# A two-layer conditional kernel on one core: x loaded first, the first weights in halves, six banks for the first products, remainders on GpSimd, another order of all engines' work

## The chip, the cores and the metric

The kernel runs on 1 core of one Trainium2 chip. The metric is the device time of one execution in microseconds (us), lower is better; the median over three runs stands for a kernel. The engines of a core are named as in the profile: PE is TensorE (matmuls; PEld its weight loads), DVE is VectorE, ACT is ScalarE, POOL is GpSimd, SP is SyncE, which here issues DMAs.

## What is computed

Eight rows of tokens x (8 x 256 x 256, the dims in that order: row, token, feature) go through two residual layers. Each row picks its own expert in both.

```python
# layer 0: ALPHA = 2, hidden F = 1024, rank 16 + 16
hidden_i = x @ wi.T + 2 * (x @ common_wi_a.T) @ common_wi_b.T + 2 * (x @ Ea[e0].T) @ Eb[e0].T
hidden_i = relu(hidden_i)
hidden_o = hidden_i @ wo.T + 2 * (hidden_i @ common_wo_a.T) @ common_wo_b.T + expert_lora(hidden_i)
x = x + hidden_o
# layer 1: hidden 1024, 192 shared outputs and 64 of the row's expert
h = gelu(x @ fc1_w.T + fc1_b)
x = x + concat([h @ fc2_w.T + fc2_b, h @ experts_w[e1].T + experts_b[e1]])
```

## The kernel before

Every value is split in two float32r numbers, a rounded one (`_hi`) and the remainder (`_lo`), and each product is three matmuls: hi by hi, hi by lo, lo by hi. ACT makes the rounded part (a copy, relu or gelu), DVE the remainder (a subtraction), PE multiplies. Two rows form a pair; p or q counts the four pairs, b the eight rows.

Per pair there are these units of PE, each written out by hand in the program's order:

- `a_base(p, i)` with `a_experts(p, i)`, i = 0 to 7: stage A, a block of 128 of the 1024 hidden features, six matmuls of 512 columns and two of 256 for the low-rank part. They go to a PSUM bank `a_bank(p, i)` (two banks, for pair 0 four: `ps_a` and `ps_c`). Then `relu` on ACT makes h_hi, `lo_h` on DVE h_lo.
- `unit_low(p)`: the low-rank factor of stage A, eight matmuls of 256 columns, then `round_low` and `lo_low`.
- `fold(b, j)`, j = 0 to 3: the low-rank part of wo, multiplied out for row b's expert, two matmuls of 256 columns into the one bank `ps_w`; then `sum_w` (DVE) adds wo, `round_w` (ACT) and `lo_w` (DVE) split the sum. A fold waits until the `sum_w` before it has read the bank.
- `unit_b(b, j)`: stage B, twelve matmuls of 256 columns with the folded weights; then `sum_x1`, `round_x1`, `lo_x1`.
- `unit_c(q, k)`, k = 0 to 7: stage C, six matmuls of 512 columns; `gelu` on ACT writes g and its rounded part, `lo_g` the remainder.
- `unit_d(q, k)`, a `unit_d0` (three matmuls of 512) and a `unit_d1` (six of 256): stage D; then `out_first`, `out_second` and the stores.

No loop and no scheduler sets the order: each engine's function ends with a list of calls, and semaphores tie the lists together. So an instruction that waits holds up all that stands behind it on its engine. SP issues nearly all loads in its own list; loads of a row's factors read the row's expert number from `idx_sb` first. The factors `b1` (96 x 1024, padded to 128) and `f2` (96 x 1280) are rounded by ACT in place (`round_b1`, `round_f2`), and DVE overwrites 32 partitions with the remainder (`lo_b1`, one subtraction of 32 x 1024; `lo_f2`, one of 32 x 256 and one of 32 x 1024). `f2` has one buffer: `round_f2(b)` waits for `fold(b - 1, 3)`, and `load_f2(b)` for `lo_f2(b - 1)`. GpSimd does nothing but four memsets. `warm_up()`, nine matmuls of zeros, stands last on PE.

Of the kernel before, what the change touches and what calls it, by code (L numbers as in the profile page):

```python
# [5 lines left out]
P = 128  # L6
B, T, D = 8, 256, 256
F = 1024
# [6 lines left out]
NJ = 4  # L15
# [10 lines left out]
def program(nc, x, a1_table, b1_table, f2_table, experts_in, wi, wo, fc1, fc2, bias1, bias2, idx, out):  # L26
# [4 lines left out]
    with ExitStack() as ctx:  # L31
# [53 lines left out]
        in_wi = [sem(f"in_wi{j}") for j in range(NJ)]  # L85
# [13 lines left out]
        a_done, b_done, c_done, d_done = sem("a_done"), sem("b_done"), sem("c_done"), sem("d_done")  # L99

        x_rounded, x_ready = sem("x_rounded"), sem("x_ready")
        wi_rounded, wi_ready = sem("wi_rounded"), sem("wi_ready")
        a1_rounded, a1_ready = sem("a1_rounded"), sem("a1_ready")
        low_rounded, low_ready = sem("low_rounded"), sem("low_ready")
        b1_rounded, b1_ready = sem("b1_rounded"), sem("b1_ready")
# [8 lines left out]
        out_made = sem("out_made")  # L114
# [31 lines left out]
        def _(sp):  # L146
# [72 lines left out]
            def load_expert(q):  # L219
# [71 lines left out]
        def _(pe):  # L291
# [123 lines left out]
            def unit_d1(q, k):  # L415
                if k == 0:
                    pe.wait_ge(expert_ready, 2 * q + 2)
                    if q:

                        pe.wait_ge(out_made, DC * q)  # L420
                for v in range(2):
                    mm = d1_products(q, k, v, ps_d[1][:, v * T:(v + 1) * T], k == v == 0)
                mm.then_inc(d_done, 1)

            def unit_d(q, k):
                unit_d0(q, k)
                unit_d1(q, k)
# [7 lines left out]
            def unit_d1_last(v):  # L435
# [839 lines left out]
```

## Time and profile before

| | us |
|---|---|
| median of 3 runs | 215.68 (215.65 to 217.5) |
| the profiled execution, its own time | 216.03 |
| its span | 214.0 |
| PE, busy | 204.2 (95%), 1225 matmuls |
| DVE, busy | 141.4 (66%) |
| ACT, busy | 121.2 (57%) |
| POOL, busy | 0.2 |
| DMA | 18.84 MB, 88 GB/s on the mean |

The span is what the trace shows from the first instruction to the last landing; the execution's own time lies 2.0 us above it. A matmul's modelled length overlaps that of the next, so that the distance from one start to the next is what it costs. Rows of DVE and ACT overlap a little in the same way.

### The profile page before, as it was taken

How to read it: one execution, taken by the hardware profiler on the slowest of the kernel's cores; microseconds unless marked ns; L12 is line 12 of the kernel's file. 1: busy time of each engine (PE TensorE's matmuls, PEld its weight loads, DVE VectorE, ACT ScalarE, POOL GpSimd, SP SyncE). 2: the span in 40 equal slices, each digit the busy share in tenths (PEclk: the TensorE clock that was granted, in tenths of full speed). 3: DMA queues.
4: the chain of work that ended last, by engine and by line, in shares of the span. 5: the costliest groups of instructions: out<-in, count | busy, mean ns of one | idle time of the engine just before them, and what ended most of it. 6: DMA issues, size and time to landing. Idle time of an engine off the chain costs nothing.

```text
span 214.0 us, 3325 instructions
## 1 busy us (share of the span) xinstructions
PE 204.2 (95%) x1225; PEld 181.0 (85%) x1225; DVE 141.4 (66%) x215; ACT 121.2 (57%) x193; POOL 0.2 (0%) x4
## 2 busy tenths in 40 slices
PE   0796999999999999999999999999999999999998
PEld 0584898988898899988889989988888999988895
DVE  0569999878893779598679477863692545324631
ACT  3658587759893756265695547515853522467700
POOL 0000000000000000000000000000000000000000
DMA  5786963050520050630316403000023000001111
GB/s 182 234 307 192 334 230 114 25 188 3 176 63 3 2 188 3 190 98 0 90 54 187 156 5 92 2 3 0 0 103 95 3 0 0 3 0 49 49 49 52
DMA packets 8114, 18.84 MB, mean 88 GB/s; under 512 B 2210, under 2 KB 2466, under 8 KB 7842
## 3 DMA queue, kind: packets, MB, share of 16 engines
q1 hardware_dynamic: 7810, 18.10, 26.6%
q10 hardware_dynamic: 288, 0.52, 0.8%
q8 instruction: 10, 0.16, 0.3%
q14 instruction: 6, 0.05, 0.1%
HBM read 16.52 MB, written 2.10 MB: 87 GB/s over the span
## 4 chain that ended last, share of the span: by engine, by line
PE 86%; DVE 5%; DMA 4%; SPq 2%; issue 1%; ACT 1%; ACTq 0%
PE ps_c L293 7%; PE ps_c L294 7%; PE ps_c L295 7%; PE ps_b L293 7%; PE ps_d L294 7%; PE ps_d L293 7%; PE ps_d L295 7%; PE ps_b L295 7%; PE ps_b L294 6%; PE ps_a L314 6%; PE ps_a L318 6%; PE ps_a L322 6%; PE ps_w L362 3%; PE ps_a L332 3%; DMA f_raw<-f_dram 3%
## 5 line engine op out<-in xcount | busy, mean ns | idle before, releaser
L293 PE MATMUL ps_b<-h_hi,w_hi 128*128 128x256 f32 x128 | 36.3, 284 | 0.2 <-DVE x L965 0.2
L295 PE MATMUL ps_b<-h_hi,w_lo 128*128 128x256 f32 x128 | 36.2, 283 | 0.0
L294 PE MATMUL ps_b<-h_lo,w_hi 128*128 128x256 f32 x128 | 36.2, 283 | 0.0
L682 ACT ACTIVATE g_full<-ps_c,bias_sb 128x512 f32<-128x512 f32 x32 | 21.9, 685 | 20.8 <-PE ps_c L295 16.3
L314 PE MATMUL ps_a<-x_hi,wi_hi 128*128 128x512 f32 x60 | 24.7, 412 | 6.8 <-ACT wi_hi L629 6.8
L950 DVE SCALAR_TENSOR_TENSOR h_lo<-ps_a,h_hi 128x512 fp32r<-128x512 f32 x30 | 20.5, 687 | 14.2 <-ACT h_hi L673 14.2
L666 ACT ACTIVATE w_hi<-w_sum 128x512 fp32r<-128x512 f32 x32 | 20.0, 626 | 17.1 <-DVE w_sum L939 16.5
L939 DVE SCALAR_TENSOR_TENSOR w_sum<-ps_w,wo_raw 128x512 f32<-128x512 f32 x32 | 22.0, 686 | 11.6 <-PE ps_w L362 11.4
L673 ACT ACTIVATE h_hi<-ps_a 128x512 fp32r<-128x512 f32 x30 | 17.7, 593 | 19.6 <-PE ps_a L332 17.7
L956 DVE TENSOR_TENSOR g_lo<-g_full,g_hi 128x512 fp32r<-128x512 f32 x28 | 19.0, 686 | 14.6 <-ACT g_hi L691 14.3
L294 PE MATMUL ps_d<-g_lo,fc_hi 128*128 128x256 f32 (+1 forms) x80 | 25.7, 321 | 0.0
L293 PE MATMUL ps_d<-g_hi,fc_hi 128*128 128x256 f32 (+1 forms) x80 | 25.6, 320 | 0.0
L295 PE MATMUL ps_d<-g_hi,fc_lo 128*128 128x256 f32 (+1 forms) x80 | 25.6, 319 | 0.0
L293 PE MATMUL ps_c<-x_hi,fc_hi 128*128 128x512 f32 x64 | 25.1, 393 | 0.0
L294 PE MATMUL ps_c<-x_lo,fc_hi 128*128 128x512 f32 x64 | 25.1, 393 | 0.0
L293 PEld LDWEIGHTS ps_b<-h_hi,w_hi 128*128 128x128 f32 x128 | 24.5, 191 | 0.6 <-DVE x L965 0.4
L295 PE MATMUL ps_c<-x_hi,fc_lo 128*128 128x512 f32 x64 | 24.9, 389 | 0.0
L294 PEld LDWEIGHTS ps_b<-h_lo,w_hi 128*128 128x128 f32 x128 | 24.5, 192 | 0.2
L318 PE MATMUL ps_a<-x_lo,wi_hi 128*128 128x512 f32 x60 | 24.6, 409 | 0.0
L295 PEld LDWEIGHTS ps_b<-h_hi,w_lo 128*128 128x128 f32 x128 | 24.5, 192 | 0.0
L322 PE MATMUL ps_a<-x_hi,wi_lo 128*128 128x512 f32 x60 | 24.3, 405 | 0.0
L945 DVE TENSOR_TENSOR w_lo<-w_sum,w_hi 128x512 fp32r<-128x512 f32 x32 | 21.6, 686 | 0.5
(94 smaller groups left out, 348.5 us busy)
## 6 DMA issues: line engine op xcount, KB each, us to landing
f_raw<-f_dram SPq DMA_DIRECT2D x8, 480.0 KB, 4.3
b_raw<-b_dram SPq DMA_DIRECT2D x7, 512.0 KB, 3.4
expert_raw<-experts_in_dram SPq DMA_DIRECT2D x8, 256.5 KB, 3.5
x_raw<-x_dram SPq DMA_DIRECT2D x8, 256.0 KB, 3.4
out_dram<-x SPq DMA_DIRECT2D x7, 256.0 KB, 2.0
wo_raw<-wo_dram SPq DMA_DIRECT2D x1, 1024.0 KB, 7.4
raw<-fc_dram SPq DMA_DIRECT2D x1, 1024.0 KB, 5.3
raw<-fc_dram SPq DMA_DIRECT2D x1, 768.0 KB, 4.7
```

The costliest lines, as they stand in the source:

```text
L293: pe.matmul(acc, w[0], v[0], start=start, stop=False, skip_group_check=True)
L294: pe.matmul(acc, w[0], v[1], start=False, stop=False, skip_group_check=True)
L295: return pe.matmul(acc, w[1], v[0], start=False, stop=stop, skip_group_check=True)
L314: pe.matmul(a_bank(p, i)[:, :], wi_hi[:, j, w], x_hi[:, c, :], start=c == 0, stop=False, skip_group_check=True)
L318: pe.matmul(a_bank(p, i)[:, :], wi_hi[:, j, w], x_lo[:, c, :], start=False, stop=False, skip_group_check=True)
L322: pe.matmul(a_bank(p, i)[:, :], wi_lo[:, j, w], x_hi[:, c, :], start=False, stop=False, skip_group_check=True)
L666: act.activation(w2_hi[:, j, :], w_sum[:, n % 2, :], ACT.Copy).then_inc(w_rounded, 1)
L682: act.activation(g_full[:, k % 2, :], ps_c[k % 2][:, :], ACT.Gelu, bias=bias1_sb[:, k:k + 1])\
L939: dve.scalar_tensor_tensor(out=w_sum[:, n % 2, :], in0=ps_w[:, :], scalar=ALPHA, in1=wo_raw[:, j, :], op0=ALU.mult, op1=ALU.add).then_inc( ...
L945: dve.tensor_tensor(w2_lo[:, j, :], w_sum[:, n % 2, :], f(w2_hi[:, j, :]), ALU.subtract)\
L950: dve.scalar_tensor_tensor(out=h_lo[:, i, :], in0=a_bank(p, i)[:, :], scalar=0.0, in1=f(h_hi[:, i, :]), op0=ALU.max, op1=ALU.subtract).the ...
L956: dve.tensor_tensor(lo, g_full[:, k % 2, :], f(hi), ALU.subtract).then_inc(g_ready, 1)
```

## The change

Loads: x's first two halves come first, the first quarter of wi comes in two halves of its columns, `load_idx` and the last two quarters of wi go out from ACT's queue at its start, and SP's list has another order. ACT's gelu table is loaded first (`load_table`), after DVE's `clear()`, and PE begins with `warm_up()`. Stage A of pair 0 uses six banks (`ps_d` too) and is cut in halves over the features of x for i = 0 and 1. `lo_f2` and six of the eight `lo_b1` go to GpSimd; the first two `lo_b1` stay on DVE (`lo_first_b1`). `unit_d` and `unit_a` are taken apart into their parts, and `d_done` and `out_made` become one semaphore for each half. All four lists have another order.

```diff
+        in_first_wi = [sem("in_first_wi0"), sem("in_first_wi1")]
-        a_done, b_done, c_done, d_done = sem("a_done"), sem("b_done"), sem("c_done"), sem("d_done")
+        a_done, b_done, c_done = sem("a_done"), sem("b_done"), sem("c_done")
+        d0_done, d1_done = sem("d0_done"), sem("d1_done")
...
-            return ps_c[i - 2] if p == 0 and 2 <= i < 4 else ps_a[i % 2]
+            return (ps_c + ps_d)[i - 2] if p == 0 and 2 <= i < 6 else ps_a[i % 2]
...
+            def load_first_wi(c):
+                sp.dma_start(first_wi_raw(c), first_wi(wi, c)).then_inc(in_first_wi[c], 16)
...
-            load_wi(0)
-            load_idx()
             load_first_x(0)
+            load_first_wi(0)
             load_first_x(1)
+            load_first_wi(1)
             load_wi(1)
+            load_a1(0)
             load_b1(0)
-            load_a1(0)
+            load_f2(0)
             load_b1(1)
-            load_f2(0)
             load_wo()
+            load_biases()
+            load_a1(1)
             load_f2(1)
-            load_x(1)
-            load_a1(1)
             load_b1(2)
             load_fc1()
+            load_x(1)
             load_expert(0)
...
+                if p == i == 0:
+                    pe.wait_ge(first_wi_rounded[c], 1)
...
+            def a_base(p, i):
                 for c in range(DC):
+                    a_half(p, i, c)
...
+            warm_up()
+            a_half(0, 0, 0)
+            a_half(0, 1, 0)
+            a_half(0, 0, 1)
+            a_half(0, 1, 1)
             a_base(0, 2)
             a_base(0, 3)
+            unit_low(0)
+            a_base(0, 4)
+            a_base(0, 5)
             a_experts(0, 0)
+            fold(0, 0)
             a_experts(0, 1)
             a_experts(0, 2)
             a_experts(0, 3)
-            fold(0, 0)
             fold(0, 1)
+            a_experts(0, 4)
             fold(0, 2)
-            unit_a(0, 4)
-            unit_a(0, 5)
+            a_experts(0, 5)
+            a_base(0, 6)
+            fold(0, 3)
+            a_experts(0, 6)
+            a_base(0, 7)
+            a_experts(0, 7)
             unit_b(0, 0)
...
-                    act.wait_ge(d_done, DC * (n - RING + 1))
+                    act.wait_ge(d0_done, n - RING + 1)
+                    act.wait_ge(d1_done, n - RING + 1)
...
+            load_idx()
+            load_table()
+            load_wi(2)
+            load_wi(3)
             round_x(0, 0)
             round_x(0, 1)
-            round_wi(0)
+            round_first_wi()
             round_wi(1)
...
+        @block.gpsimd
+        def _(pool):
+            def lo_b1(b):
+                u = b % 2
+                pool.wait_ge(b1_rounded, b + 1)
+                rows = slice(2 * RANK, 3 * RANK)
+                pool.tensor_tensor(b1[rows, u, :], b1_raw[rows, :], f(b1[rows, u, :]), ALU.subtract)\
+                    .then_inc(b1_ready, 1)
+
+            def lo_f2(b):
+                pool.wait_ge(f2_rounded, b + 1)
+                rows = slice(RANK, 2 * RANK)
+                pool.tensor_tensor(f2[rows, 0:D], f2_raw[rows, 0:D], f(f2[rows, 0:D]), ALU.subtract)
+                rows = slice(2 * RANK, 3 * RANK)
+                pool.tensor_tensor(f2[rows, D:FACW], f2_raw[rows, D:FACW], f(f2[rows, D:FACW]), ALU.subtract)\
+                    .then_inc(f2_ready, 1)
+
+
+            lo_f2(0)
+            lo_f2(1)
+            lo_b1(2)
...
```

Three places of the order. First PE, from the first expert matmul of pair 0 on; `ps_a0` to `ps_c1` are banks of stage A, `ps_w` that of the folds, the brackets name the semaphores waited for. Before:

```order
L332 MATMUL ps_a0<-low,b1 128x256 [waits b1_ready,low_ready]
L332 MATMUL ps_a0<-low,b1 128x256 [waits b1_ready]
L332 MATMUL ps_a1<-low,b1 128x256 x2
L332 MATMUL ps_c0<-low,b1 128x256 x2
L332 MATMUL ps_c1<-low,b1 128x256 x2
L362 MATMUL ps_w<-f2 128x256 [waits f2_ready]
L362 MATMUL ps_w<-f2 128x256
L362 MATMUL ps_w<-f2 128x256 [waits w_summed]
```

After, the same place:

```order
L351 MATMUL ps_a0<-low,b1 128x256 [waits first_b1_ready,low_ready]
L351 MATMUL ps_a0<-low,b1 128x256 [waits first_b1_ready]
L377 MATMUL ps_w<-f2 128x256 [waits f2_ready]
L377 MATMUL ps_w<-f2 128x256
L351 MATMUL ps_a1<-low,b1 128x256 x2
L351 MATMUL ps_c0<-low,b1 128x256 x2
L351 MATMUL ps_c1<-low,b1 128x256 x2
L377 MATMUL ps_w<-f2 128x256 [waits w_summed]
L377 MATMUL ps_w<-f2 128x256
L351 MATMUL ps_d0<-low,b1 128x256 x2
```

The first fold now stands between the expert matmuls of i = 0 and i = 1, and the expert matmuls fill the time from fold to fold.

Second ACT, from its first instruction; `a`, `b`, `f` are the tiles a1, b1 and f2, `low` that of `round_low`. Before:

```order
L625 ACT_TABLE_LOAD
L625 ACTIVATE x_hi<-x_raw 128x512 [waits in_x0]
L625 ACTIVATE x_hi<-x_raw 128x512 [waits in_x1]
L629 ACTIVATE wi_hi<-raw 128x512 [waits in_wi0]
L629 ACTIVATE wi_hi<-raw 128x512 [waits in_wi1]
L637 ACTIVATE a<-a_raw 128x4x96 [waits in_a1_even]
L653 ACTIVATE b<-b_raw 128x1024 [waits in_b1]
L653 ACTIVATE b<-expert_raw 128x1024 [waits in_b1_second]
L642 ACTIVATE low<-ps_b 128x512 [waits low_done]
L659 ACTIVATE f<-f_raw 96x1280 [waits in_f2]
L730 DMA raw<-wi_dram 128x512 x2
```

After, from the second rounding of x on (ahead of it stand the index load, the table load, the two loads of wi and the first rounding of x):

```order
L693 ACTIVATE x_hi<-x_raw 128x512 [waits in_x1]
L697 ACTIVATE wi_hi<-raw 128x256 [waits in_first_wi1]
L701 ACTIVATE wi_hi<-raw 128x512 [waits in_wi1]
L709 ACTIVATE a<-a_raw 128x4x96 [waits in_a1_even]
L701 ACTIVATE wi_hi<-raw 128x512 [waits in_wi2]
L701 ACTIVATE wi_hi<-raw 128x512 [waits in_wi3]
L725 ACTIVATE b<-b_raw 128x1024 [waits in_b1]
L731 ACTIVATE f<-f_raw 96x1280 [waits in_f2]
L714 ACTIVATE low<-ps_b 128x512 [waits low_done]
L725 ACTIVATE b<-expert_raw 128x1024 [waits in_b1_second]
```

The rounding of f2 has moved ahead of those of `low` and of the second b1, and all four quarters of wi stand before them.

Third GpSimd, from the start of its own list, which has no rows before:

```order
L1300 ISA
L1300 TENSOR_TENSOR f<-f_raw,f 32x256 [waits f2_rounded]
L1302 TENSOR_TENSOR f<-f_raw,f 32x1024
L1300 TENSOR_TENSOR f<-f_raw,f 32x256 [waits f2_rounded]
L1302 TENSOR_TENSOR f<-f_raw,f 32x1024
L1294 TENSOR_TENSOR b<-b_raw,b 32x1024 [waits b1_rounded] x2
```

These subtractions stood on DVE; the `ISA` row is an instruction that loads GpSimd's code.

## Rows read from the trace of the kernel before

**Rows 1.** Page, part 1: busy us of each engine, share of the span, instructions.
```profile
PE 204.2 (95%) x1225; PEld 181.0 (85%) x1225; DVE 141.4 (66%) x215; ACT 121.2 (57%) x193; POOL 0.2 (0%) x4
```

**Rows 2.** Waits of PE: line <- what it waited for: us in total, times, longest.
```profile
PE ps_a L314 <- ACT wi_hi L629: 6.8, 1, 6.8
PE ps_w L362 <- DVE w_sum L939: 1.6, 2, 0.8
```

**Rows 3.** Windows: us, busy of each engine, granted clock (PEclk), DMA share, GB/s.
```profile
20.14:34.16 14.02, 13.74 (x90) 12.22 (x88) 13.61 (x22) 10.87 (x20) 0.00 (x0) 1.00 0.72 239
34.16:211.02 176.86, 176.86 (x1082) 158.86 (x1083) 116.72 (x179) 99.21 (x159) 0.00 (x0) 1.00 0.20 61
```

**Rows 4.** Timeline of PE: start us, us, line, operation [idle before it <- releaser].
```profile
7.77 0.63 PE L322 MATMUL ps_a<-x_hi,wi_lo 128*128 128x512 f32 x1
...
12.04 0.33 PE L349 MATMUL ps_b<-x_hi,a 128*128 128x256 f32 x1
...
17.20 0.50 PE L362 MATMUL ps_w<-f 96*128 96x256 f32 x2 [0.27 <-DVE f L929]
18.52 0.50 PE L362 MATMUL ps_w<-f 96*128 96x256 f32 x2 [0.82 <-DVE w_sum L939]
...
202.55 0.39 PE L293 MATMUL ps_d<-h_hi,fc_hi 128*128 128x512 f32 x1
...
205.27 0.28 PE L293 MATMUL ps_d<-g_hi,fc_hi 128*128 128x256 f32 x1
```

**Rows 5.** The chain that ended last, 33 to 35: start us, us, what.
```profile
33.42 0.70 DVE x L965
...
34.16 0.38 PE ps_b L293
```

**Rows 6.** Timeline, the last microseconds.
```profile
211.02 2.12 PE L433 MATMUL ps_a<-zero 128*128 128x512 bf16 x9
211.22 0.48 DVE L1002 SCALAR_TENSOR_TENSOR x<-ps_w,expert_bias,x 128x256 f32<-128x256 f32 x1 [2.39 <-PE ps_w L295]
```

**Rows 7.** Timeline of SP's issues, 0 to 10.
```profile
1.56 0.82 SPq L157 DMA_DIRECT2D x_raw<-x_dram  x2
...
7.52 0.34 SPq L182 DMA_DIRECT2D expert_raw<-b_dram  x1
```

**Rows 8.** The chain, 0 to 18: two loads, issue to landing.
```profile
1.19 2.04 DMA idx_sb<-idx_dram
...
8.63 5.53 DMA f_raw<-f_dram
```

**Rows 9.** Windows of the loads at the start, columns as in rows 3.
```profile
0.00:8.00 8.00, 1.25 (x3) 0.94 (x4) 2.44 (x4) 3.63 (x5) 0.20 (x4) 1.00 0.66 203
8.00:9.00 1.00, 1.00 (x3) 0.76 (x3) 0.11 (x1) 0.12 (x1) 0.00 (x0) 1.00 0.45 73
9.00:14.00 5.00, 5.00 (x21) 4.07 (x20) 2.86 (x4) 3.00 (x4) 0.00 (x0) 1.00 0.94 311
```

**Rows 10.** Timeline of ACT, 0 to 20.
```profile
4.90 1.28 ACT L625 ACTIVATE x_hi<-x_raw 128x512 fp32r<-128x512 f32 x2 [2.88 <-DMA x_raw<-x_dram]
...
10.78 1.06 ACT L653 ACTIVATE b<-expert_raw 128x1024 fp32r<-128x1024 f32 x1 [0.44 <-DMA expert_raw<-b_dram]
13.23 0.60 ACT L642 ACTIVATE low<-ps_b 128x512 fp32r<-128x512 f32 x1 [1.39 <-PE ps_b L351]
14.19 1.28 ACT L659 ACTIVATE f<-f_raw 96x1280 fp32r<-96x1280 f32 x1 [0.36 <-DMA f_raw<-f_dram]
```

**Rows 11.** Timeline of DVE, 9 to 37.
```profile
11.87 1.22 DVE L922 TENSOR_TENSOR b<-expert_raw,b 32x1024 fp32r<-32x1024 f32 x1 [0.28 <-ACT b L653]
...
15.50 0.41 DVE L927 TENSOR_TENSOR f<-f_raw,f 32x256 fp32r<-32x256 f32 x1 [0.95 <-ACT f L659]
...
20.26 0.68 DVE L950 SCALAR_TENSOR_TENSOR h_lo<-ps_c,h_hi 128x512 fp32r<-128x512 f32 x1
20.86 1.28 DVE L945 TENSOR_TENSOR w_lo<-w_sum,w_hi 128x512 fp32r<-128x512 f32 x2
```

**Rows 12.** Timeline of POOL: all that it does are four such rows.
```profile
0.24 0.10 POOL L1264 MEMSET const-float32-0.0<- 128x1 f32 x1 [0.24 <-issue]
```

More of the change, by code:

```diff
@@ new lines, in _ @@
+            unit_c(0, 3)
+            a_base(1, 5)
+            fold(2, 2)
+            a_experts(1, 4)
+            unit_b(2, 0)
+            fold(2, 3)
+            a_experts(1, 5)
+            unit_c(0, 4)
+            a_base(1, 6)
+            unit_c(0, 5)
+            a_base(1, 7)
+            a_experts(1, 6)
+            a_experts(1, 7)
+            unit_b(2, 1)
+            unit_d1(0, 0)
+            unit_d1(0, 1)
+            unit_d1(0, 2)
+            fold(3, 0)
+            unit_d1(0, 3)
@@ L504, in _ @@
+            unit_d0(0, 0)
+            unit_d0(0, 1)
+            unit_d0(0, 2)
+            unit_c(0, 6)
+            unit_d0(0, 3)
+            unit_c(0, 7)
+            unit_d0(0, 4)
+            a_base(2, 0)
+            unit_d0(0, 5)
+            unit_b(2, 2)
+            unit_low(2)
             fold(3, 1)
-            unit_c(0, 7)
+            unit_b(2, 3)
             fold(3, 2)
-            unit_d(0, 4)
-            unit_b(2, 3)
-            unit_low(2)
+            unit_d1(0, 4)
+            unit_d1(0, 5)
@@ L533, in _ @@
             unit_c(1, 3)
-            unit_a(2, 7)
-            unit_b(4, 0)
+            a_base(2, 2)
+            a_base(2, 3)
+            unit_c(1, 4)
+            unit_c(1, 5)
+            unit_d0(1, 0)
+            unit_d0(1, 1)
+            unit_d0(1, 2)
+            unit_d0(1, 3)
+            unit_d1(1, 0)
+            unit_d1(1, 1)
+            unit_d1(1, 2)
+            fold(4, 2)
+            a_experts(2, 2)
+            a_experts(2, 3)
+            unit_d1(1, 3)
+            fold(4, 3)
@@ L536, in _ @@
+            unit_d1(1, 4)
+            unit_c(1, 6)
+            unit_d0(1, 4)
+            unit_d0(1, 5)
+            unit_c(1, 7)
+            a_base(2, 4)
+            a_base(2, 5)
+            a_experts(2, 4)
+            a_experts(2, 5)
+            fold(5, 0)
+            unit_b(4, 0)
+            a_base(2, 6)
+            a_base(2, 7)
+            a_experts(2, 6)
+            a_experts(2, 7)
+            unit_d1(1, 5)
+            fold(5, 1)
             unit_b(4, 1)
             unit_b(4, 2)
-            fold(5, 1)
@@ new lines, in _ @@
+            a_experts(3, 3)
+            a_experts(3, 4)
+            unit_d1(2, 0)
+            fold(6, 2)
+            unit_d1(2, 1)
+            unit_d1(2, 2)
+            fold(6, 3)
+            unit_d0(2, 3)
+            unit_c(2, 4)
+            unit_c(2, 5)
+            a_base(3, 5)
+            a_base(3, 6)
+            unit_d0(2, 4)
+            a_experts(3, 5)
+            a_experts(3, 6)
+            unit_d1(2, 3)
+            unit_d1(2, 4)
+            unit_c(2, 6)
+            unit_c(2, 7)
@@ L581, in _ @@
+            a_base(3, 7)
+            unit_b(6, 0)
+            fold(7, 0)
+            a_experts(3, 7)
             unit_b(6, 1)
+            unit_b(6, 2)
             fold(7, 1)
-            unit_b(6, 2)
+            unit_b(6, 3)
             fold(7, 2)
-            unit_b(6, 3)
-            unit_c(2, 6)
+            unit_d1(2, 5)
+            unit_d1(2, 6)
             unit_b(7, 0)
```

685 lines of the change are left out of this document (326 added, 359 removed).

## The prediction, made before the run

> **What bounds it now.** I read the page's head first: TensorE is busy for 204.2 of the span's 214.0 us, no other engine for more than 141.4 [rows 1]. The waits of TensorE come next, and two are of any size: 6.8 us before the first matmul, 1.6 us before folds [rows 2]. Then the engines by stretches. From 34.16 to 211.02 TensorE is busy throughout, VectorE for 116.72 of these 176.86 us [rows 3]. So from `unit_b(1,0)` to the end the kernel is bound by the number of matmuls, and whatever can be won lies before 34.16 us. Starts of matmuls, not their modelled lengths, give the rate [rows 4]: 12 of 512 columns start in 2.72 us late in the run (0.227 us each; 202.55 to 205.27), 48 of 256 columns in 5.75 us (0.12 each; to 211.02 [rows 6]). Early on, 10 of 512 columns take 4.27 us from 7.77 to 12.04, or 0.427 us each: the lower of TensorE's two clock levels (1.2 and 2.4 GHz), though the windows' granted clock reads 1.00 throughout [rows 3]. From 12.04 on it is at the higher one.
>
> Up to 34.16 TensorE does 48 matmuls of `a_base(0,*)` (10.9 us), 16 of the experts (1.9), `unit_low(0)` (8 x 0.12 = 0.96), seven folds (7 x 0.24 = 1.7) and `unit_b(0,*)` (48 x 0.12 = 5.8): 21.2 us. So 34.16 - 21.2 = 12.9 us are lost: 6.75 at the start, 12 x 0.2 = 2.4 to the slow clock, the rest around the first folds and just ahead of `unit_b(1,0)` at 34.16 [rows 4, 5]. VectorE is busy for 13.61 of the 14.02 us up to 34.16 [rows 3]: behind the folds it is the bound. The tail: the last useful matmul ends at some 211.2, an add of 0.48 us follows, then a store up to 214.0. The nine warm-up matmuls from 211.02 (2.12 us) end before that [rows 6], so taking them away from there gives nothing; the rest of the tail stays as it is.
>
> **Part by part.** The matmuls of the result are the same, so the sum asks when each early piece can run.
>
> *Loads.* SyncE issues a plain load every 0.41 us (two in 0.82) and one with an index every 1.1 us (7.52 to 8.63) [rows 7, 8]. In the new order five plain loads stand first, to about 2.85. The index load moves to ScalarE's queue, some 0.4 us earlier; before, it landed at 3.23 and the fourth indexed load went at 7.52, so the first at 4.2, 0.95 us behind it [rows 7, 8]. Hence `a1` at 3.8 and 4.9, `b1(0)` at 6.0, `f2(0)` at 7.1, `b1(1)` at 8.2, `wo` at 8.6. Before, `b1(1)` went at 7.52 and `f2(0)` at 8.63: one is later, one earlier. And `wi` 2 and 3 (512 KB) now travel ahead of them. Bytes up to the end of `b1(1)`: x 512 KB, wi 1,024, a1 64, b1 1,024, f2 480, or 3.18 MB. The queues moved 203 GB/s in the first 8 us (1.62 MB), 73 in the ninth, where no load was outstanding, and 311 after that [rows 9]. With that gap filled, `b1(1)` lands at 8 + 1.56/311 GB/s = 13.0. `wo` (1 MB more) lands at 16.4. SyncE then holds `load_f2(1)` for GpSimd's `f2_ready`, with `b1(2)`, `fc1`, `x(1)` and an expert behind it: issued from about 18 on, x(1) lands at some 26, wanted at 28. `f2(0)` took 5.53 us with a large load behind it [rows 8]: 7.1 + 5.5 = 12.6.
>
> *x first, halves, warm-up.* x waited to 4.90 for a load issued third, at 1.56 [rows 7, 10]: 3.3 us. Issued first it is there by 4.1, rounded by 4.7 (ScalarE's new issues and its table load fall into its wait of 2.88 us). Nine warm-up matmuls at 0.427 us fill the time from about 0.9 to 4.7, so the first real matmul is at 4.7, not 6.75. But the second halves share the queue with `wi` 2 and 3, and TensorE will hardly have finished both halves before 8.4 (9.8 if the extra 512 KB come first). `a_base(0,2)` and `(0,3)` (2.73 us), `unit_low` (0.96) and, thanks to two more PSUM banks, `a_base(0,4)` and `(0,5)` (2.73) bring it to `a_experts(0,0)` at 14.8 to 16.2. Those last 2.73 us stood behind the folds before.
>
> *What it waits for there.* The second expert matmul needs `b1(1)` rounded by ScalarE and its remainder from VectorE. ScalarE takes them in order: `round_f2(0)` 12.6 to 13.9 (1.28 us), `round_low(0)` to 14.5 (0.60), `round_b1(1)` to 15.6 (1.06); VectorE adds 1.22, so 16.8 [rows 10, 11]. The fold can then start at 17.0, if GpSimd has made `f2`'s remainder. So the early gains on x, halves and clock are mostly spent waiting here: with an end at 16.2 instead of 14.8 nothing would change.
>
> *GpSimd's price.* No row of before shows a tensor_tensor on GpSimd, only a memset of one element at 0.10 us [rows 12]. Lower bound: VectorE's own 0.41 + 1.22 = 1.63 us for `lo_f2` [rows 11]. Upper bound, an estimate from that row: three passes (read, read, write) one after the other, 4.9. I take twice VectorE, 3.3, in the middle, as neither row is near. The first fold then starts at t = 13.9 + 3.3 = 17.2 (17.0 at the lower bound, 18.8 at the upper); before, 17.20 [rows 4]. The Trainium skill (GPSIMD Engine Reference, section 3.1) gives about 2.6 cycles an element at 1.2 GHz for an operation of two inputs, by which an estimate for `lo_f2` is 2.8 us and the sum would come out 0.4 to 0.5 us lower; no run here shows it yet.
>
> *From the first fold to `unit_b(1,0)`.* Before: 34.16 - 17.20 = 16.96 us. After, fold to fold costs 1.32 us while VectorE adds (17.20 to 18.52 [rows 4]), so `fold(0,1)` is at t + 1.32 and `fold(0,2)` at t + 2.64, with the experts inside. From there: `fold(0,2)` 0.34, experts 0.24, `a_base(0,6)` 1.37, `fold(0,3)` and experts 0.48, `a_base(0,7)` 1.37, experts 0.24, `unit_b(0,0..1)` 2.88, `fold(1,0)` 0.34 after a wait of 0.3, `unit_b(0,2..3)` 2.88, folds 0.48, `a_base(1,0)` 1.37, `unit_low(1)` 0.96: 13.25. So `unit_b(1,0)` starts at t + 15.9. The wait of 0.3: `f2(1)` can be rounded only after `fold(0,3)`, at t + 5.2, plus 1.28 and GpSimd's time, against `fold(1,0)` at t + 9.6. It is 0 up to a price of 3.0 us and 1.9 us at 4.9. VectorE's 21 operations up to the sum of x1 take 0.60 us each (starts at 20.26 and 20.86 [rows 11]): 12.9 us and two small ones, inside 15.9. Before, it also had there `lo_f2(1)` 1.63, `lo_b1(2)` 1.22 and two `lo_wi` of 0.60; this is what brings the two late stalls down.
>
> *Sum.* By then `a_base(1,0)` and `unit_low(1)` (2.33 us) are done too, which came later before. Gain = 34.16 - (t + 15.9) + 2.33 = 20.6 - t = 3.4 us at t = 17.2; 3.9 at GpSimd's lower price (t = 17.0, no wait at `fold(1,0)`); 0.2 at the upper (1.8 less the other 1.6). After that I cost the new order at 0: a chain of three operations of 512 columns (0.60 to 0.68 us each [rows 10, 11]) takes about 2.2 us with its hops, and the tightest place I followed, `unit_b(7,3)` to `unit_c(3,0)`, leaves 0.72 + 2.05 = 2.8 us of matmuls; VectorE loses 8 x 1.63 + 6 x 1.22 = 20.4 us of its 141.4. Without that cover each such chain would cost its shortfall. The split counters and the one activation table moved to the start lie under these. The profiled execution took 216.03 us, its span 214.0 (2.0 around it); the median is 215.68. From the median: 215.68 - 3.4 = 212.3, a ratio of 0.984.
>
> **Rivals.**
> *A, the loads eat it.* If both queues together move no more than before and the gap isn't filled, everything up to the fold is 1 to 2.5 us later: t about 19, 214.1. For it: 0.94 busy DMA from 9 to 14 [rows 9]; against: the gap at 8 to 9.
> *B, GpSimd late.* A price near 4.9, or a slow first call: TensorE is in order, and the fold stands between expert groups, so each microsecond after 17.2 costs one. It ends at 215.5, and is slower than before only from t = 20.6 on. GpSimd's queue holds an instruction before the first remainder that before's has not. The Trainium skill (GPSIMD Engine Reference, section 2.1) says that the first call of a freshly loaded kernel pays about 6 us; if after the wait, t is about 23.
> *C, the shared port (slower).* If VectorE's operations with two SBUF inputs stand still while GpSimd runs, `lo_b1(1)` waits for `lo_f2(0)`, its experts and the fold follow, and the `lo_w` of 23 to 29 us wait for `lo_f2(1)` and `lo_b1(2)`. At 3.3 us a piece: t = 13.9 + 3.3 + 1.2 + 0.2 = 18.6, and two more holds of 1 to 2 us where VectorE has 2 us to spare: about 214.5. At 4.9: t = 20.2 and 3 us more, 218.3. It decides from a price of some 4 us. The Trainium skill (SBUF — State Buffer, section "SBUF: two separate sides") states that lock, whole instruction, between just these two kinds; the trace has no GpSimd work to test it.
> *D, new stalls after 34 us.* Before has none there, so the new order can only lose; C and D in halves have shorter leads. 1 to 3 us: 213.3 to 215.3.
>
> **Numbers.** Forecast 0.53 (its own range 211.5 to 213.4); A 0.13, B 0.11, C 0.15, D 0.08. About 1%, 2.2 us, is what a measurement here tells from no change. Faster by over 1%: the forecast but for 0.03, and a part of D (0.04): 0.54. Slower by over 1%: C at the high price and a slow first call, 0.15. The same: 0.31. For 8 in 10 the range goes from 210.6 (lower price, loads 1.3 us earlier) to 216.8 (part of C).
>
> **What would show it.** Right: first real matmul near 4.7 at the high rate soon after, `a_experts(0,0)` waiting for VectorE's `lo_first_b1`, first fold near 17.2, no wait of TensorE over 0.3 us after 33. Wrong: a first fold after 19 (loads or GpSimd: the row before it tells), VectorE rows of 0.69 us stretched to 2 beside GpSimd rows, or TensorE waiting for g or folds after 40 us.

## The result, and the profile after

The changed kernel takes 218.95 us (median of 20), the kernel before beside it 216.5: a ratio of 1.0076 without the two slowest executions of after, 95% interval 1.0042 to 1.011. That is about 1% on the slower side; the forecast of 212.3, and its range to 216.8, missed it. Over all runs, executions of both kernels come either at a mean granted clock of 0.995 and more ("full clock" below: before 216.0, after 217.35, medians of 26 and 10) or at 0.98 to 0.99 (218.2 and 219.9, medians of 53 and 20). The profile of after shows 0.983 (219.94 us), that of before, on which the sum was made, 1.000; so at equal clock 5.0 us are to be explained, and 2.6 more in this profile.

The page of after, head, busy row and granted clock in 40 slices:

```profile
span 218.0 us, 3333 instructions
...
PE 207.5 (95%) x1225; PEld 182.3 (84%) x1225; DVE 134.0 (61%) x195; ACT 119.2 (55%) x192; POOL 41.7 (19%) x26
...
PEclk9997599999999999999999999999999999999999
```

Against [rows 1], 20.4 us of remainders left VectorE, and its busy time fell by only 7.4. The groups of lines on VectorE (busy us, mean ns) say where most of the other 13 went; `w_lo` before, then three groups after:

```profile
L945 DVE TENSOR_TENSOR w_lo<-w_sum,w_hi 128x512 fp32r<-128x512 f32 x32 | 21.6, 686 | 0.5
```

```profile
L1023 DVE TENSOR_TENSOR w_lo<-w_sum,w_hi 128x512 fp32r<-128x512 f32 x32 | 30.0, 946 | 3.9 <-ACT w_hi L738 3.7
L1017 DVE SCALAR_TENSOR_TENSOR w_sum<-ps_w,wo_raw 128x512 f32<-128x512 f32 x32 | 22.0, 687 | 14.6 <-PE ps_w L377 14.1
...
L1028 DVE SCALAR_TENSOR_TENSOR h_lo<-ps_a,h_hi 128x512 fp32r<-128x512 f32 x28 | 19.0, 686 | 16.5 <-ACT h_hi L745 16.5
```

`w_lo`, both inputs in SBUF, took 686 ns before and takes 946 now. `w_sum` and `h_lo`, one input from PSUM, are as they were: 19 operations with a PSUM input overlap a GpSimd subtraction in this trace, and each takes 0.68 or 0.69 us. The timeline of after from 14 to 24 (start and length in us) shows one case and what follows from it:

```profile
14.82 0.73 POOL L1300 TENSOR_TENSOR f<-f_raw,f 32x256 fp32r<-32x256 f32 x1 [14.38 <-ACT f L731]
15.62 2.35 POOL L1302 TENSOR_TENSOR f<-f_raw,f 32x1024 fp32r<-32x1024 f32 x1
...
16.21 2.84 DVE L1008 TENSOR_TENSOR b<-expert_raw,b 32x1024 fp32r<-32x1024 f32 x1 [0.26 <-ACT b L725]
...
19.10 0.39 PE L351 MATMUL ps_a<-low,b 128*128 128x256 f32 x1 [2.72 <-DVE b L1008]
19.33 0.42 PE L377 MATMUL ps_w<-f 96*128 96x256 f32 x2
...
23.26 0.63 PE L327 MATMUL ps_a<-x_hi,wi_hi 128*128 128x512 f32 x1
23.69 0.63 PE L331 MATMUL ps_a<-x_lo,wi_hi 128*128 128x512 f32 x1
```

The remainder of `b1(1)` (1.22 us before [rows 11]) takes 2.84: it starts at 16.21, GpSimd's instruction ends at 15.62 + 2.35 = 17.97, and it ends 1.1 us after that. I call this a hold: the operation stands still until GpSimd's ends, and the profile shows it by its length, not as a wait. e4 to e6 test that reading. TensorE stands for 2.72 us, the first fold starts at 19.33 (17.20 before [rows 4]), and 512 columns then take 0.43 us: TensorE's lower clock level, after that idle time. The waits of TensorE answer [rows 2]:

```profile
PE ps_b L304 <- DVE w_lo L1023: 2.8, 3, 1.1
PE ps_a L351 <- DVE b L1008: 2.7, 1, 2.7
```

**A ledger.** TensorE's time lost in each profile: the start of the first real matmul, and from there every start-to-start time less 0.2272 us (512 columns) or 0.1197 (256), summed over five stretches of the trace (us; a loss counts where it begins). All rows but "after" are at full clock (e5 excepted); the experiments are explained below.

| kernel | first matmul | to 15.5 | 15.5-26 | 26-48 | 48-145 | later | sum | us at full clock |
|---|---|---|---|---|---|---|---|---|
| before | 6.75 | 2.65 | 2.71 | 1.02 | 0.48 | 0.25 | 13.9 | 216.0 |
| after (first profile) | 5.32 | 1.51 | 6.43 | 2.08 | 2.53 | 0.06 | 17.9 | - |
| after, again | 5.36 | 2.18 | 2.85 | 1.97 | 2.49 | 0.05 | 14.9 | 217.35 |
| e10, remainders left out | 5.28 | 1.79 | 2.31 | 0.19 | 0.16 | 0.03 | 9.8 | 211.95 |
| e11, the same in before | 6.98 | 1.70 | 2.67 | 0.91 | 0.47 | 0.24 | 13.0 | 215.2 |
| e1, all on VectorE | 5.35 | 1.72 | 3.50 | 4.02 | 1.59 | 0.06 | 16.2 | 218.2 |
| e2, f2(0) on VectorE | 5.15 | 2.56 | 2.99 | 2.01 | 2.49 | 0.05 | 15.3 | 217.1 |
| e7, four on VectorE | 5.55 | 1.65 | 3.55 | 3.55 | 0.57 | 0.05 | 14.9 | 216.8 |
| e8, e7 and a new head | 5.32 | 1.98 | 3.61 | 4.32 | 0.58 | 0.06 | 15.9 | 217.7 |
| e9, six on VectorE | 5.84 | 2.21 | 2.01 | 1.99 | 0.55 | 0.04 | 12.6 | 214.9 |
| e5, idle subtractions in before | 6.96 | 1.52 | 5.32 | 3.10 | 13.09 | 2.65 | 32.6 | - |

### The profile page after: what moved, and what is told of

Read it like the earlier page. It is cut to its first block, busy times and chain, and to the rows that moved or that the text cites. A ratio compares the mean times of both kernels' runs of the same rounds, so it can differ in the third digit from the quotient of the medians.

```text
span 218.0 us, 3333 instructions
## 1 busy us (share of the span) xinstructions
PE 207.5 (95%) x1225; PEld 182.3 (84%) x1225; DVE 134.0 (61%) x195; ACT 119.2 (55%) x192; POOL 41.7 (19%) x26
## 4 chain that ended last, share of the span: by engine, by line
PE 81%; DVE 7%; ACT 4%; DMA 3%; SPq 2%; issue 1%; ACTq 0%
PE ps_c L305 7%; PE ps_c L304 7%; PE ps_c L306 7%; PE ps_d L305 6%; PE ps_d L304 6%; PE ps_d L306 6%; PE ps_b L304 6%; PE ps_a L327 5%; PE ps_a L331 5%; PE ps_a L337 5%; PE ps_b L306 5%; PE ps_b L305 5%; DVE w_lo L1023 4%; PE ps_w L377 4%; PE ps_a L351 3%; DMA f_raw<-f_dram 3%
## 5 line engine op out<-in xcount | busy, mean ns | idle before, releaser
L1034 DVE TENSOR_TENSOR g_lo<-g_full,g_hi 128x512 fp32r<-128x512 f32 x28 | 20.0, 724 | 21.7 <-ACT g_hi L764 21.5
L1023 DVE TENSOR_TENSOR w_lo<-w_sum,w_hi 128x512 fp32r<-128x512 f32 x32 | 30.0, 946 | 3.9 <-ACT w_hi L738 3.7
L745 ACT ACTIVATE h_hi<-ps_a 128x512 fp32r<-128x512 f32 x28 | 16.0, 593 | 25.6 <-PE ps_a L351 25.5
L1028 DVE SCALAR_TENSOR_TENSOR h_lo<-ps_a,h_hi 128x512 fp32r<-128x512 f32 x28 | 19.0, 686 | 16.5 <-ACT h_hi L745 16.5
L1300 POOL TENSOR_TENSOR f<-f_raw,f 32x256 fp32r<-32x256 f32 x8 | 6.3, 783 | 94.6 <-ACT f L731 94.6
L327 PE MATMUL ps_a<-x_hi,wi_hi 128*128 128x512 f32 x56 | 22.9, 408 | 0.8 <-ACT wi_hi L697 0.5
L331 PE MATMUL ps_a<-x_lo,wi_hi 128*128 128x512 f32 x56 | 22.5, 402 | 0.0
```

Source lines behind the costliest of these rows:

```text
L745: act.activation(h_hi[:, i, :], a_bank(p, i)[:, :], ACT.Relu).then_inc(h_rounded, 1)
L1023: dve.tensor_tensor(w2_lo[:, j, :], w_sum[:, n % 2, :], f(w2_hi[:, j, :]), ALU.subtract)\
L1028: dve.scalar_tensor_tensor(out=h_lo[:, i, :], in0=a_bank(p, i)[:, :], scalar=0.0, in1=f(h_hi[:, i, :]), op0=ALU.max, op1=ALU.subtract).the ...
L1034: dve.tensor_tensor(lo, g_full[:, k % 2, :], f(hi), ALU.subtract).then_inc(g_ready, 1)
```

## The experiments

**The changed kernel again** (no edit).

> The changed kernel once more, to stand beside these runs on one chip, and for a profile at full clock if one comes. At full clock 217.0 to 217.9; with the slow stretch after 19 us 219.6 to 220.7. At full clock the same stalls as in its first profile (about 3 us at 16, 0.9 at 21, 1.1 at 30, 0.3 at 40, 0.9 and 1.25 at 137 and 139) and 256-column matmuls of 0.12 us pitch where the first profile has 0.22.

Ratio 1.0075 (1.0033 to 1.0116). Its profile came at a clock of 0.998, 216.87 us; the timeline of 14 to 31:

```profile
14.83 2.40 POOL L1302 TENSOR_TENSOR f<-f_raw,f 32x1024 fp32r<-32x1024 f32 x1
15.70 2.61 DVE L1008 TENSOR_TENSOR b<-expert_raw,b 32x1024 fp32r<-32x1024 f32 x1 [0.26 <-ACT b L725]
...
18.59 0.40 PE L377 MATMUL ps_w<-f 96*128 96x256 f32 x2
...
28.04 2.38 POOL L1294 TENSOR_TENSOR b<-b_raw,b 32x1024 fp32r<-32x1024 f32 x1
28.32 2.65 DVE L1023 TENSOR_TENSOR w_lo<-w_sum,w_hi 128x512 fp32r<-128x512 f32 x1
```

And 133 to 140:

```profile
134.17 2.41 POOL L1302 TENSOR_TENSOR f<-f_raw,f 32x1024 fp32r<-32x1024 f32 x1
134.34 5.57 DVE L1023 TENSOR_TENSOR w_lo<-w_sum,w_hi 128x512 fp32r<-128x512 f32 x2 [1.67 <-ACT w_hi L738]
136.55 2.81 POOL L1294 TENSOR_TENSOR b<-b_raw,b 32x1024 fp32r<-32x1024 f32 x1
137.19 0.39 PE L304 MATMUL ps_b<-h_hi,w_hi 128*128 128x256 f32 x1 [0.74 <-DVE w_lo L1023]
139.97 0.39 PE L304 MATMUL ps_b<-h_hi,w_hi 128*128 128x256 f32 x1 [1.09 <-DVE w_lo L1023]
```

Two `w_lo` take 5.57 us instead of 1.3 (each ends 0.55 behind a GpSimd instruction), and TensorE waits for both. The stalls of 1.12, 0.27, 0.90 and 1.25 us are those of the first profile, 3 us earlier. At 16 us the stall was 1.56 in place of 2.99, half because TensorE reached the experts 0.69 later (16.69, after 1.34 us at the second halves of x and wi), half because the remainder of `b1(1)` ended 0.74 earlier, at 18.31.

**e1: all fourteen remainders on VectorE.** The functions `lo_b1` and `lo_f2` go from the GpSimd block into VectorE's, and their calls into its list:

```
+            lo_f2(0)
             lo_low(0)
             lo_first_b1(1)
...
             lo_w(1, 3)
+            lo_b1(3)
             lo_low(1)
             lo_x1(0)
+            lo_f2(2)
             sum_x1(1)
```

> All fourteen remainders of the second factors and of b1 from batch 2 on go back to VectorE (placed by hand at the places in its list where their inputs are rounded); loads, banks, warm-up and the new order of TensorE and ScalarE stay as in the changed kernel. Hold theory (a VectorE operation that reads two SBUF tiles stands still while GpSimd runs one): no b1 remainder over 1.4 us, no w_lo over 1.1 us; the remainder of b1(1) ends near 17.9 instead of 19.05, first fold near 18.2; the stalls at 32.8, 139 and 141 (3.3 us together) are gone; about 1.1 + 0.9 + 3.3 us less, 5 us in all, and 7.5 if the slow clock of 19 to 26 us goes too: a span of 210.5 to 213 where the changed kernel has 218.0, ratio to before 0.98 to 0.995. Rival (the loads and the new order are late by themselves, GpSimd is not the cause): the span stays within 1.5 us of 218 and the stalls at 32.8 and 139 to 142 stay. Clock theory: what decides whether 19 to 26 us is slow is the length of TensorE's idle time ahead of the first fold; at about 1.8 us in place of 2.7 it may go either way.

Ratio 1.0074 (1.0041 to 1.0107). No operation is stretched any more and the stalls at 137 and 139 are gone, as the hold theory had it. But the time is no better, which neither theory expected: 4.02 us are lost from 26 to 48. The remainder of `b1(1)`, now at its own length, and the largest new wait:

```profile
17.28 1.22 DVE L1008 TENSOR_TENSOR b<-expert_raw,b 32x1024 fp32r<-32x1024 f32 x1
```

```profile
PE ps_a L327 <- DVE h_lo L1043: 1.6, 1, 1.6
```

That wait is `a_base(1,*)` waiting for a remainder of h that stands behind `b1(3)` and `f2(2)`. In that stretch VectorE is what TensorE waits for, with GpSimd or without; the places that I chose have a share in it (e9).

**e2: only f2(0) on VectorE.** The `+` at `lo_low(0)` above, alone.

> The changed kernel with one call moved: the remainder of f2(0) back on VectorE, ahead of the remainder of low. GpSimd keeps the other thirteen. Hold theory: as with all on VectorE up to 28 us (b1(1) done near 17.9, first fold near 18.2, 1.1 us earlier than 19.33, and up to 2.5 us more if the clock stays full), but the holds near 31, 41, 139 and 141 stay with their 3.3 us: a span of 213.5 to 217. Rival (order and loads late): no change, 218.

Ratio 1.0019 (0.9979 to 1.006), 217.1 at full clock. Later holds and stalls stay (1.13 at 30.1, 0.27, 0.90, 1.25). The first gains almost nothing: `b1(1)` ends at 18.63, behind VectorE's own `f2(0)`, in place of 18.3 to 19.05.

**e3: TensorE kept busy in its wait.** Ahead of the second expert matmul:

```
+                    if p == i == 0 and u == 1:
+                        moving = zero[:, :].unsqueeze(1).broadcast_to([P, 4, P])
+                        for _ in range(12):
+                            pe.matmul(ps_w[:, :], zero[:, :], moving, start=True, stop=True)
```

> The changed kernel with twelve matmuls of zeros (128x512, 2.7 us at full clock) put into TensorE's list between the two halves of the first expert product, into the PSUM bank that the first fold starts anew: TensorE is busy in the 2.7 us in which it waits for the remainder of b1(1). Nothing else changes. Clock theory (the slow clock of 19 to 26 us follows from the idle time, and costs by itself about 2.5 us): granted clock 1.0 there, the first fold still near 19.3 (to 19.6), the end 2 to 2.7 us earlier, a span of 215.3 to 216. If the slow clock has another cause (chance of the run, power): span 218 and the slow stretch still there, or the slow clock missing in both.

The profile came out as expected (span 215.7, granted clock 1.0), the time did not: ratio 1.0114 (1.0049 to 1.018), the median 219.1 us, with three of five executions at a mean granted clock of 0.991 to 0.992. Inconclusive on what lowers the clock, but filling this wait does not by itself keep it up.

**e4: GpSimd's 32x1024 in four pieces.**

```
-                pool.tensor_tensor(b1[rows, u, :], b1_raw[rows, :], f(b1[rows, u, :]), ALU.subtract)\
+                for n in range(0, F, D):
+                    op = pool.tensor_tensor(b1[rows, u, n:n + D], b1_raw[rows, n:n + D], ...)
```

> The changed kernel with GpSimd's 32x1024 remainders cut into four of 32x256 each. Hold theory, if the hold lasts one GpSimd instruction: VectorE gets in between two pieces, the remainder of b1(1) ends near 17.9 to 18.1, no VectorE operation over about 1.9 us, stalls at 16 to 19 and 139 to 142 shorter by 1 us or more each, a span of 213 to 216. If GpSimd keeps the hold over back-to-back pieces, or its pieces have a large fixed cost: b1(1) ends at 19 or later, span 218 or more.

Timeline, 15 to 20:

```profile
15.63 3.76 POOL L1305 TENSOR_TENSOR f<-f_raw,f 32x256 fp32r<-32x256 f32 x4
16.23 1.22 DVE L1008 TENSOR_TENSOR b<-expert_raw,b 32x1024 fp32r<-32x1024 f32 x1 [0.26 <-ACT b L725]
```

VectorE gets in between two pieces: its remainder takes 1.22 us, and the mean `w_lo` falls from 946 to 731 ns. Now GpSimd is the one that stands: of its four pieces the one that meets VectorE lasts 1.70 us, the others 0.71 to 0.74, so that all take 3.76 where one instruction took 2.35, and the fold waits for it until 19.45. Ratio 1.0116 (1.0049 to 1.0183) with none of its five executions at full clock. The hold lasts one instruction, and it is mutual.

**e5 and e6: GpSimd's presence alone.** The kernel before, plus a GpSimd block:

```
+            for b in range(B):
+                for rounded in (f2_rounded, b1_rounded)[0:1 if b < 2 else 2]:
+                    pool.wait_ge(rounded, b + 1)
...
+                    pool.tensor_tensor(f2[rows, 0:F], wo_raw[rows, 0:2, :], wo_raw[rows, 2:4, :], ALU.subtract)
```

and in e6, in place of the last line, `pool.memset(f(f2[rows, 0:F]), 0.0)`; the rows are 96 to 127.

> The kernel before, unchanged on all other engines, with fourteen extra GpSimd subtractions of 32x1024 that nothing reads (inputs from wo, output into rows of f that no other instruction touches), each started when ScalarE has rounded a second factor (all 8) or a b1 (from batch 2 on): GpSimd's presence alone, in the old order, with no work taken from VectorE. Hold theory: VectorE's operations with two SBUF inputs that meet one last 1 to 2.2 us longer (w_lo, b, g_lo), those with a PSUM input stay at 0.69; VectorE busy 6 to 15 us more; at full clock the span 1 to 4 us over the 214.0 of before. Rival (GpSimd costs VectorE nothing; the changed kernel's stalls come from its order): all durations as before and span 214.

> As the run with fourteen idle subtractions on GpSimd, but each is a memset of the same 32x1024 (GpSimd writes and reads nothing). If the hold belongs to GpSimd's reading of two SBUF tiles: VectorE's durations and the span as before, 214 at full clock. If any GpSimd work on SBUF holds VectorE: w_lo and b stretched by up to the memset's length, and the span 0.5 to 3 us longer. Which it is the traces so far can't say: even chances.

e5: 234.87 us, ratio 1.0824 (1.0747 to 1.0901), far over the 1 to 4 us expected. Its groups on VectorE, then the timeline at 138:

```profile
L930 DVE TENSOR_TENSOR f<-f_raw,f 32x1024 fp32r<-32x1024 f32 x8 | 22.4, 2798 | 0.1
L940 DVE SCALAR_TENSOR_TENSOR w_sum<-ps_w,wo_raw 128x512 f32<-128x512 f32 x32 | 21.9, 686 | 11.9 <-PE ps_w L363 11.7
```

```profile
138.49 5.91 POOL L1227 TENSOR_TENSOR f<-wo_raw 32x1024 fp32r<-32x1024 f32 x2 [18.90 <-ACT f L660]
138.87 3.33 DVE L930 TENSOR_TENSOR f<-f_raw,f 32x1024 fp32r<-32x1024 f32 x1
142.23 2.72 DVE L946 TENSOR_TENSOR w_lo<-w_sum,w_hi 128x512 fp32r<-128x512 f32 x1
```

VectorE's own remainder of f2 (1.22 us before) starts with GpSimd's and waits for it in seven batches of eight; what follows waits for the next. So the size comes from where I put them, on the very event that starts VectorE's work; that they hold at all there shows that the new order isn't needed for it. e6, at 42 us:

```profile
42.01 2.01 POOL L1227 MEMSET f<- 32x1024 f32 x2 [14.18 <-ACT f L660]
42.41 1.22 DVE L930 TENSOR_TENSOR f<-f_raw,f 32x1024 fp32r<-32x1024 f32 x1
```

No hold, every mean as before, ratio 1.0025 (0.9976 to 1.0074). A GpSimd memset, which reads nothing from SBUF, leaves VectorE alone.

**e7: four on VectorE.** `lo_f2(0)` as in e2, `lo_b1(2)` behind `lo_x(1, 1)`, `lo_f2(6)` and `lo_b1(7)` around `lo_w(5, 3)`.

> The changed kernel with four of GpSimd's fourteen remainders back on VectorE: f2(0) ahead of low, b1(2) after x_lo (later than GpSimd had it, its reader comes at 38 us), f2(6) and b1(7) around w_lo(5,3). The ten that stay meet VectorE mostly in PSUM operations. Hold theory: the stalls of e2 at 30.1 (1.13), 136.5 and 139.0 (0.90 and 1.25) go, 0.3 come back; against e2 (217.0 at full clock) 2.5 to 3 us less: 214 to 214.6, against before at full clock 0.990 to 0.995. If the stalls belong to the order and not to the holds, they stay: 216.5 to 217.

Ratio 0.9993 (0.9955 to 1.0031), 216.8 at full clock where 214 to 214.6 was expected. The stalls at 137 and 139 are gone (48 to 145: 2.49 to 0.57), that of 30 too. But from 26 to 48 it loses 3.55 us, e2 2.01. Timeline:

```profile
37.60 2.39 POOL L1313 TENSOR_TENSOR b<-b_raw,b 32x1024 fp32r<-32x1024 f32 x1 [9.14 <-ACT b L725]
38.08 2.46 DVE L1038 TENSOR_TENSOR w_lo<-w_sum,w_hi 128x512 fp32r<-128x512 f32 x1 [0.97 <-ACT w_hi L738]
40.59 0.38 PE L304 MATMUL ps_b<-h_hi,w_hi 128*128 128x256 f32 x1 [1.34 <-DVE w_lo L1038]
41.19 2.39 POOL L1321 TENSOR_TENSOR f<-f_raw,f 32x1024 fp32r<-32x1024 f32 x1
41.28 2.84 DVE L1065 TENSOR_TENSOR x_lo<-x,x_hi 128x512 fp32r<-128x512 f32 x1
...
45.50 0.50 PE L327 MATMUL ps_a<-x_hi,wi_hi 128*128 128x512 f32 x1 [1.36 <-DVE h_lo L1043]
```

Shifted by a microsecond, VectorE's `w_lo` and `x_lo` now meet GpSimd's `b1(3)` and `f2(2)` nearly from their start. The earlier stall had hidden this one.

**e8: e7 with another head.** `load_b1(1)` ahead of `load_f2(0)`; ScalarE and VectorE take b1(1), low, f2(0) in this order; TensorE:

```
             a_experts(0, 0)
-            fold(0, 0)
             a_experts(0, 1)
...
             a_experts(0, 5)
+            fold(0, 0)
             a_base(0, 6)
-            fold(0, 3)
+            fold(0, 1)
```

> The previous kernel (four remainders back on VectorE) with the head reordered: b1(1) loaded and rounded ahead of f2(0); VectorE makes the remainders of b1(1), low and f2(0) in this order; TensorE does all six expert products of the first six tiles before the first fold, and puts the base products of tiles 6 and 7 between the folds. If the waits at 16 to 21 us (0.58, 1.13, 0.23, 0.71 in e2) come from f2(0) standing ahead of b1(1) on ScalarE and VectorE and from the fold standing ahead of the experts: experts reached near 16.9 without a wait, first fold near 18.2, 2 to 2.6 us less than the previous kernel: 211.5 to 212.5 at full clock, ratio to before 0.98 to 0.986, and the slow clock after 19 us rarer, as TensorE no longer idles there. If the bound there is VectorE's own work (four sums, remainders of h and w), the gain is under 1 us.

217.7 at full clock, ratio 1.0019 (0.9988 to 1.0051): a miss. The experts no longer wait, but f2(0), now loaded behind b1(1), is rounded only from 15.69 on, and the fold waits for it until 18.70; from there VectorE has the same work to do, and the two holds of e7 are there again (stalls of 1.74 at 40 and 1.52 at 45).

**e9: six on VectorE.** e7 and two more, placed where VectorE has room:

```
+            lo_b1(3)
             lo_w(1, 3)
...
             lo_h(1, 0)
+            lo_f2(2)
             lo_fc1(0)
```

> The changed kernel with six remainders back on VectorE: the four of the kernel with four moved, b1(3) ahead of w_lo(1,3) and f2(2) behind h_lo(1,0). In the kernel with four moved the stall of 30 us came back as 1.50 at 38.97 (w_lo(1,3) held to the end of GpSimd's b1(3)) and 1.52 at 43.86 (x_lo held to the end of GpSimd's f2(2), and h_lo behind it). Hold theory: with those two off GpSimd no VectorE operation is held between 26 and 64 us; the two stalls shrink to 0.4 and 0.5, 2 us less than with four moved (216.85 at full clock): 214.5 to 215.3, against before 0.993 to 0.997. If VectorE's own work bounds the stretch from 17 to 48 us, the 2.85 us of work that it takes over eat most of it: 216 to 216.8, and stalls of the same sum elsewhere.

Ratio 0.9872 (0.9832 to 0.9912), 214.9 at full clock: faster than both kernels. Timeline at 36 to 40:

```profile
36.75 1.22 DVE L1014 TENSOR_TENSOR b<-b_raw,b 32x1024 fp32r<-32x1024 f32 x1 [0.32 <-ACT b L725]
38.00 0.69 DVE L1038 TENSOR_TENSOR w_lo<-w_sum,w_hi 128x512 fp32r<-128x512 f32 x1
...
39.44 0.69 DVE L1065 TENSOR_TENSOR x_lo<-x,x_hi 128x512 fp32r<-128x512 f32 x1
```

1.22 us of work on VectorE replaces holds of 1.8 and 2.2 (`w_lo` 2.46 and `x_lo` 2.84 in e7, 0.69 each here; f2(2) costs it 1.63 behind `h_lo`). The eight that stay on GpSimd meet VectorE mostly in operations with a PSUM input; between 48 and 145 us TensorE loses 0.55 us.

**e10 and e11: the remainders cost nothing.** Fourteen remainders cut to 8 columns each, in the changed kernel (on VectorE, at the places of e1) and in the kernel before:

```
-                dve.tensor_tensor(b1[rows, u, :], b1_raw[rows, :], f(b1[rows, u, :]), ALU.subtract)\
+                dve.tensor_tensor(b1[rows, u, 0:8], b1_raw[rows, 0:8], f(b1[rows, u, 0:8]), ALU.subtract)\
```

> Leaves out most of the fourteen remainders of the second factors and of b1 from batch 2 on: VectorE makes 8 columns of each and signals, GpSimd does nothing; all else as in the changed kernel. It shows what the change would give if GpSimd's work cost neither VectorE nor TensorE anything, as my sum had it. If the hold is the whole error: the gain forecast comes, less the later start seen (first matmul 5.3 in place of 4.7): 212.3 to 213.5 at full clock, no stall over 0.5 us after 34 us. If the new head brings nothing even then (VectorE's other work bounds it): 214.5 or more.

> The kernel before with the same work left out (8 columns of each remainder of f2, and of b1 from batch 2 on). With the other run it parts the change in two: what VectorE gains from losing this work in the old order, and what the new loads, warm-up, banks and order give once it is lost. If TensorE's list after 34 us hides VectorE, as the profile of before suggested (no stall over 0.36 us): it gains only ahead of 34 us, 0.5 to 1.5 us (f2(0) stands ahead of the first fold): 214.6 to 215.6 at full clock.

e10: 211.95 us, ratio 0.9723 (0.9675 to 0.9771). e11: 215.2 at full clock, ratio 0.9936 (0.9889 to 0.9982). The waits of TensorE in e10:

```profile
PE ps_a L446 <- DVE zero L1110: 1.0, 1, 1.0
PE ps_a L351 <- DVE b L1008: 0.9, 1, 0.9
PE ps_a L327 <- ACT wi_hi L697: 0.7, 1, 0.7
PE ps_w L377 <- DVE w_sum L1030: 0.5, 1, 0.5
PE ps_a L327 <- DVE wi_hi L981: 0.3, 1, 0.3
```

None begins behind 20 us. Loads, warm-up, banks and order are worth 215.2 - 211.95 = 3.2 us once VectorE is rid of that work. GpSimd's doing it costs 217.35 - 211.95 = 5.4, its own time and the holds together; VectorE's doing it at the places of e1 costs 6.2, the division of e9 3.0.

## Why the prediction was wrong

**The step that failed** is "VectorE loses 8 x 1.63 + 6 x 1.22 = 20.4 us of its 141.4", with the new order after 34 us costed at 0: GpSimd's work was priced for its own length and at nothing for VectorE. VectorE lost 7.4 us. In the sum, "VectorE adds 1.22, so 16.8" is where it enters first: the remainder of `b1(1)` took 2.61 us and ended at 18.31. Rival C named the mechanism, with a chance of 0.15, and it is what happened; e4 to e6 show the hold on its own, by kind of operand. The Trainium skill (SBUF — State Buffer, section "SBUF: two separate sides") says that a VectorE operation with two SBUF inputs and a GpSimd operation that reads SBUF exclude each other for a whole instruction, whichever starts first. The traces agree: 2.84 us against 1.22 in one direction, 1.70 against 0.72 for a piece of GpSimd's in the other (e4), and none beside a memset (e6).

**Rival C was too small as well.** It put the holds up to 29 us and came to 214.5. Two of its three are there (`b1(1)` at 16, `w_lo(0,3)` at 28 to 31), about as priced: in the second profile GpSimd ends at 17.23 where C had 17.2, and t is 18.59 where it had 18.6. The third hold did not come, as only operations with a PSUM input stood beside `lo_f2(1)`. C missed `w_lo(1,3)`, `w_lo(5,2)` and `w_lo(5,3)`: 0.27, 0.90 and 1.25 us of TensorE at 40 and 137 to 140, where `unit_b` waits for each. That VectorE is idle for a third of that stretch [rows 3] hides nothing, because one held operation stands in a chain. Rival D's "1 to 3 us" of new stalls after 34 us came too (2.4), but by C's mechanism: e10 has the same order and no such stall.

**The steps one by one.**
- First real matmul: 4.7 said, 5.32 measured. x was rounded in time; the first half of wi, issued second, reached VectorE only at 4.88. With the warm-up ahead, 512 columns take 0.23 us from 6.5 us on, but for a few waits (before: 0.43 up to 12.04 [rows 4]).
- Experts reached at 14.8 to 16.2: 16.00 and 16.69 in the two profiles. f2(0) rounded by 13.9, b1(1) by 15.6: 14.74 and 16.17 in the first profile, 13.96 and 15.66 in the second, so the loads (rival A) are late in one execution and not in the other.
- GpSimd's price of 3.3 us for `lo_f2`: 0.73 + 2.35 = 3.1, near. By the Trainium skill (GPSIMD Engine Reference, section 3.1) the estimate was 2.8, 0.3 less than measured. The first call takes 0.73 us beside a mean of 0.78 for all eight, so rival B's slow first call, "if after the wait", is out.
- First fold t = 17.2: 19.33, and 18.59 at full clock. In e10 it is 17.59.
- `unit_b(1,0)` at t + 15.9: t + 16.8 (35.38) with the hold of 1.12 us in it, t + 15.3 (32.92) in e10.
- Sum at full clock: t 1.4 late, 0.9 more up to `unit_b(1,0)`, 0.3 + 2.15 behind it: 4.7 of the 5.0 us missed. The other 0.3 is the base: the sum starts from 215.68, before at full clock takes 216.0.
- With the remainders free the rest of the sum holds: at "GpSimd's lower price" it gives 215.68 - 3.9 = 211.8, and e10 takes 211.95. That it is so close is in part luck, as t is 0.6 later there than the 17.0 of that case, and the stretch behind it 0.3 shorter.
- The slow clock after a wait had no place in the sum. In the first profile it costs some 2.3 us: the first fold is 0.74 us later than in the second profile, the stall behind 30 us 3.0 later. What decides it stays open (e3).
- VectorE as the bound "behind the folds" was named for before, and counted for after with its own operations alone (12.9 us inside 15.9). e1 and e8 show that up to 48 us an earlier head, or a remainder put back in a wrong place, mostly changes what waits for VectorE.

## What to carry to other kernels

Work handed to GpSimd is not taken off VectorE when both read SBUF: list what VectorE does beside each GpSimd instruction, and count as held, for the rest of that instruction, every operation with two SBUF inputs; count GpSimd as held where VectorE's started first. Put GpSimd's work beside operations that read PSUM, and leave the few that would meet a chain TensorE waits for on VectorE (with the same loads and nearly the same order, e9's eight moved and six kept gained 1.3% on the kernel before; fourteen moved lost 0.8%). To test such a premise, run the kernel once with the disputed work left out: e10 told in one run that the rest of the sum was about right.

## What the runs showed of the hardware

- The hold is mutual and lasts one instruction. GpSimd's 32x1024 subtraction takes 2.35 to 2.42 us where it starts first and up to 2.82 where a VectorE operation with two SBUF inputs is under way; such an operation that meets its start takes up to 2.86 us in place of 0.69. With a PSUM input it takes 0.69 beside GpSimd too. A memset of the same size takes 0.95 us and holds nothing.
- After a stall of 2.99 us ahead of the first fold the granted clock read 0.7 and 0.5 in the two slices from 16.4 to 27.3 us, with matmuls of 512 columns 0.43 us apart, the lower of the two levels; after a stall of 1.56 us in the same kernel it read 1.00 there.
- Removing one hold exposed the next: 1.13 us taken away at 30 came back as 1.50 and 1.52 at 39 and 44 (e7).
